# Turning each step's attention sums on VectorE straight from their PSUM bank, without ScalarE's copy

## The diff under test

ScalarE no longer copies the sums, and the tile `o_sb` is gone. For the first 15 steps VectorE's transpose reads `o_ps` itself. In VectorE's order it now stands where the step's last product stands in TensorE's order, behind the last row-maximum piece ahead of that product, and waits for the product; before, it stood a slot later, among the side work. TensorE's first product of the next step waits for the transpose. The reciprocals stay in their slot.

```diff
-    DVE_SIDE[O_SLOT[s] + 1] += [("DT", s), ("R", s)]
+    DVE_SIDE[O_SLOT[s] + 1].append(("R", s))
...
-        o_sb = sb("o_sb", [P, 2, HALF])
...
                     if s:
-                        pe.wait_ge(o_copied, s)
+                        pe.wait_ge(o_turned, s)
...
-                    if n == STEPS - 1:
-                        dve.wait_ge(pv_done, GROUPS[name[2]][2] + 1)
-                        sums = sums_of(name[2])[:, cols]
-                    else:
-                        dve.wait_ge(o_copied, n + 1)
-                        sums = o_sb[:, n % 2, cols]
-                    nc.vector.transpose(o_t[:, n % 2, cols], sums).then_inc(o_turned, 1)
+                    dve.wait_ge(pv_done, (GROUPS[name[2]][2] if n == STEPS - 1 else FIRST[n + 1] - 1) + 1)
+                    nc.vector.transpose(o_t[:, n % 2, cols], sums_of(group(name))[:, cols]).then_inc(o_turned, 1)
...
                 between = list(between)
-                for op in [op for op in ops if op in SA_AT]:
-                    taken(op)
-                    if between:
-                        side(between.pop(0))
+                for op in ops:
+                    if op in SA_AT:
+                        taken(op)
+                        if between:
+                            side(between.pop(0))
+                    elif op[0] == "PV" and op[1] + 1 in FIRST[1:STEPS]:
+
+                        side(("DT", FIRST.index(op[1] + 1) - 1))
                 for name in between:
                     side(name)
...
-            def copy_sums(s):
-
-                act.wait_ge(pv_done, FIRST[s + 1])
-                if s >= 2:
-                    act.wait_ge(o_turned, s - 1)
-                nc.scalar.copy(o_sb[:, s % 2, :], o_ps[:, :]).then_inc(o_copied, 1)
...
                 for h in range(R):
-                    if h == R - 1 and z in O_SLOT[:STEPS - 1]:
-                        copy_sums(O_SLOT.index(z))
                     unit = R * z + h
```

More of the change, by code:

```diff
@@ L457, in build @@
         pv_done = sem("pv_done")
-        o_copied = sem("o_copied")
         o_turned = sem("o_turned")
```

## The computation

```python
xn = _layernorm(x, axis=-1)
# attention
q = _apply_rope((xn @ wq).reshape(b, s, 32, 16).transpose(0, 2, 1, 3), cos, sin)
k = _apply_rope((xn @ wk).reshape(b, s, 8, 16).transpose(0, 2, 1, 3), cos, sin)
v = (xn @ wv).reshape(b, s, 8, 16).transpose(0, 2, 1, 3)
k, v = jnp.repeat(k, 4, axis=1), jnp.repeat(v, 4, axis=1)
scores = jnp.einsum('bhqd,bhkd->bhqk', q, k) / HEAD_DIM ** 0.5
probs = jax.nn.softmax(jnp.where(causal, scores, -jnp.inf), axis=-1)
out = jnp.einsum('bhqk,bhkd->bhqd', probs, v)
s = out.transpose(0, 2, 1, 3).reshape(b, s, DIM) @ wo
# gate and result
g = silu(jnp.einsum('bsi,oi->bso', xn, weight * scale_weight[:, None]) + bias)
return x + s * g
```

## Baseline

| | before |
|---|---|
| median time, us | 324.9 |
| the profiled execution: time, us | 325.44 |
| its span (slowest core, core 2), us | 323.5 |
| spans of the 8 cores, us | 318.3 to 323.5 |
| TensorE busy, us (share) | 305.0 (94%) |
| VectorE busy, us (share) | 244.0 (75%) |
| ScalarE busy, us (share) | 196.0 (61%) |
| GpSimd busy, us (share) | 127.4 (39%) |
| chain that ended last: TensorE, VectorE, ScalarE | 74%, 8%, 5% |

### Profiler output for the unedited kernel

One profiled execution on the slowest core, in us unless ns is written; L12 is line 12 of the kernel. 1 busy time (PEld: TensorE's weight loads), 2 busy tenths in 40 slices (PEclk: granted clock), 3 DMA queues, 4 the chain that ended last, 5 costly groups with the idle time before them and its releaser, 6 DMA issues.

```text
span 323.5 us, 13847 instructions; the slowest of 8 cores (318.3 to 323.5 us)
## 1 busy us (share of the span) xinstructions
PE 305.0 (94%) x6063; PEld 182.0 (56%) x6063; DVE 244.0 (75%) x457; ACT 196.0 (61%) x434; POOL 127.4 (39%) x200
## 2 busy tenths in 40 slices
PE   6899987999999999999989999999999999999994
PEld 6875432766656776555547555555465555644560
DVE  4568974857897868989998877879989999920235
ACT  2114022736577658665785665676878888798940
POOL 5200969255567796532322033124122221214243
PEclk9799998999999999999999999999999999999999
DMA  7984597925103440650301004004020020000003
GB/s 162 306 269 118 128 155 146 212 51 115 56 12 80 126 99 4 170 131 4 85 2 32 26 3 118 3 5 117 2 56 3 12 48 4 4 2 2 2 2 133
DMA packets 17506, 24.28 MB, mean 75 GB/s; under 512 B 5294, under 2 KB 11302, under 8 KB 17318
## 3 DMA queue, kind: packets, MB, share of 16 engines
q1 hardware_dynamic: 16486, 22.22, 27.7%
q10 hardware_dynamic: 960, 1.18, 1.3%
HBM read 17.16 MB, written 6.03 MB: 72 GB/s over the span
## 4 chain that ended last, share of the span: by engine, by line
PE 74%; DVE 8%; DMA 6%; ACT 5%; issue 3%; SPq 2%; POOL 1%; DVEq 0%; ACTq 0%
PE st L923 18%; PE pp L765 18%; PE o_ps L956 16%; PE pp L872 13%; DVE mp L987 5%; ACT probs L1223 4%; PE pp L771 3%; DMA bias_bc<-bias 2%; DMA w_qk<-wqk 2%; PE pp L881 2%; PE pp L812 1%; PE pp L900 1%; DMA k_parts<-parts 1%; DVE y_f L1079 1%; PE pp L951 1%
## 5 line engine op out<-in xcount | busy, mean ns | idle before, releaser
L1223 ACT ACTIVATE probs<-st 128x512 f32<-128x512 f32 (+3 forms) x384 | 167.9, 495 | 75.7 <-PE st L923 73.9
L987 DVE TENSOR_REDUCE mp<-pp 128x1 f32<-128x512 f32 (+10 forms) x297 | 172.5, 625 | 30.5 <-PE pp L881 20.2
L923 PE MATMUL st<-q_stack,k_stack 99*32 99x512 bf16 (+14 forms) x1536 | 132.1, 312 | 3.0 <-ACT probs L1223 2.3
L872 PE MATMUL pp<-k_stack,q_stack 96*32 96x512 bf16 (+15 forms) x1432 | 114.7, 314 | 2.3 <-DVE mp L987 1.6
L1308 POOL TENSOR_SCALAR_AFFINE_SELECT probs<-probs 128x512 f32<-128x512 f32 x64 | 41.3, 645 | 106.0 <-ACT probs L1223 105.6
L923 PEld LDWEIGHTS st<-q_stack,k_stack 99*32 99x32 bf16 x1536 | 56.1, 96 | 41.9 <-ACT probs L1223 20.4
L956 PE MATMUL o_ps<-probs,v_ones 128*32 128x512 f32 (+3 forms) x704 | 77.4, 483 | 0.1
L872 PEld LDWEIGHTS pp<-k_stack,q_stack 96*32 96x32 bf16 x1432 | 51.8, 96 | 43.1 <-issue 20.7
L881 PE MATMUL pp<-k_stack,q_stack 128*32 128x32 bf16 (+1 forms) x980 | 48.6, 187 | 2.1 <-issue 2.1
L881 PEld LDWEIGHTS pp<-k_stack,q_stack 128*32 128x32 bf16 x980 | 34.2, 97 | 14.6 <-issue 10.3
L765 PE MATMUL pp<-w_f,xn_T 128*32 128x512 f32 x256 | 33.9, 609 | 1.6 <-DVE y_f L1079 1.4
(11 more groups left out here) (89 smaller groups left out, 268.2 us busy)
## 6 DMA issues: line engine op xcount, KB each, us to landing
q_stack<-q_parts SPq DMA_DIRECT2D x15, 192.0 KB, 4.2
q_parts<-parts SPq DMA_DIRECT2D x9, 256.0 KB, 4.4
x_t<-x SPq DMA_DIRECT2D x8, 256.0 KB, 6.9
out<-x_t SPq DMA_DIRECT2D x8, 256.0 KB, 2.2
q_stack<-q_parts SPq DMA_DIRECT2D x15, 128.0 KB, 3.9
w_qk<-wqk SPq DMA_DIRECT2D x5, 256.0 KB, 9.2
cos_sin<-rope_q SPq DMA_DIRECT2D x2, 512.0 KB, 6.9
w_f<-wf SPq DMA_DIRECT2D x1, 1024.0 KB, 11.9
```

The costliest lines, as they stand in the source:

```text
L872: mm = nc.tensor.matmul(to[rows, 0:own], q_stack[0:DATA_ROWS, n % QBUF, mine], k_stack[0:DATA_ROWS, first // HALF, g, start:start + own], ...
L923: mm = nc.tensor.matmul(st[rows, unit % ST_BANKS, a[j]:b[j]], k_stack[0:ROWS, kt // HT, s % KV, keys_of_strip(kt, j)], q_stack[0:ROWS, s % ...
L987: nc.vector.tensor_reduce(mp[:, n % 2, 0 if edge else 1, block:block + count], got[:, 0:count * width].rearrange("p (b k) -> p b k", b=cou ...
L1223: nc.scalar.activation(probs[:, z % PBUF, h, 0:n], st[:, unit % ST_BANKS, 0:n], ACT.Exp).then_inc(exp_done, 1)
```

## On the chip

New time over old: 0.9945, so faster.

The kernel after takes 323.46 us (median of 35 runs) where the kernel before takes 325.4 us (34 runs): ratio 0.9945, 95% interval 0.9927 to 0.9962. That is 1.8 us less (0.0055 x 325.4), with an interval from 1.2 to 2.4 us.

What follows compares the result with a forecast made beforehand. TensorE was taken to bound the kernel; 2.2 us of idle time gone, part coming back as waits, left net 1.4 us off 324.9 us, so 323.5 us, between 321.0 and 326.5.

Steps and rivals of the forecast that it cites:

- TensorE bounds the kernel, and that ScalarE matters only where its lag reaches it: Whole kernel: TensorE busy 305.0 of 323.5 us, its matmuls idle for ScalarE's exponentials only 2.3 us, in 5 places.
- about 5 idle times of 0.43 us go, 2.2 us: Step boundaries, mostly in the second half: TensorE's idle time behind the exponentials goes, about 5 times 0.43, 2.2 us.
- 0.8 us come back because VectorE's pieces free their banks later: VectorE's pieces behind the transpose get banks 0.7 us later; part of 2.2 us returns as waits, net 1.4 us.
- the transpose would end ahead of the first product with 0.25 to 0.7 us to spare: At the examined boundary: transpose from about 229.3 to 230.0, ahead of the product at 230.68 or 230.25.
- The boundary that the forecast was worked out on: Boundary between two steps: last product ends at 228.79, copy runs 229.30 to 229.90, TensorE idles 0.43 us.
- at worst the product waits 0.4 us at each of 15 boundaries: Step boundaries: VectorE later at most, first product waits about 0.4 us each, 329.5 us; slower by over 2%: 4%.
- transposes from PSUM take as long as from SBUF: VectorE's 15 transposes of 0.701 us, now reading PSUM instead of SBUF, were counted at the same length.
- The net, 1.4 us less: Whole kernel: 2.2 us of idle time gone, part back as waits elsewhere, net 1.4 us.

## Looking back

### Why the prediction was right, and where not

The main cause of the measured outcome (ratio 0.9945, 1.8 us less) is that ScalarE's copy of the sums no longer stands ahead of the slot's fourth exponential. That exponential frees the bank for the next slot's third scores, and at the boundaries that waited these stand directly ahead of the next step's first product. With a copy of the same size put back in that place, read by nobody, the kernel took 0.9989 of the time before; with the kernel before left whole but for the copy moved behind the fourth exponential, 0.9952. TensorE's matmuls waited for exponentials 2.3 us before, 2.4 us with the idle copy ahead, 0.8 us after and 0.7 us with the copy moved behind. Turning the sums straight from PSUM wasn't needed for the gain. In the stretch from GpSimd's first mask of step 7 to that of step 15, which repeats within 0.02 us, the sum is 0.94 us less: the idle copy moved from ahead of the fourth exponential to behind it gives 1.01 us, leaving it out 0.33 us more, and the new hand-over itself costs 0.40 us.

- **That TensorE bounds the kernel, and that ScalarE matters only where its lag reaches it: right.** ScalarE gave up 6.5 us of busy time and the kernel 1.8 us.
- **That about 5 idle times of 0.43 us go, 2.2 us: the mechanism was right, the term mis-sized.** Five waits of 2.3 us became two of 0.8 us, so 1.5 us went. Only four of the five stood at a boundary between steps (0.98, 0.43, 0.42 and 0.30 us); the fifth, 0.20 us, stood inside a step and stayed. The longest, from step 7 to 8, shrank to 0.59 us only; there a tanh of 0.64 us also stands ahead of the fourth exponential, and no run tells what it costs. The Trainium skill, "Perfetto Trace Analysis", section "Optimizing Scalar/DVE Operations", says that where ScalarE or VectorE isn't saturated but causes bubbles on other engines, breaking up instructions may let work complete sooner. The case here is a close one: ScalarE at 61%, bubbles on TensorE, and it was enough to change the order of two instructions; no run here broke one up.
- **That 0.8 us come back because VectorE's pieces free their banks later: the sum was about right, and this was one of two causes.** The pieces' banks did come free later from step 2 to 3 and from 5 to 6, where their weight loads waited 1.6 and 0.6 us for VectorE in place of 0.9 and 0.3 us, and every core lost 0.22 and 0.15 us; the total of these waits hides it (13.3 to 13.5 us on the slowest cores). The other cause stood at nothing in the forecast's sum: two waits of the next step's first product, 0.52 us and 0.35 us, behind steps 10 and 12.
- **That the transpose would end ahead of the first product with 0.25 to 0.7 us to spare, with the combining of the maxima behind it: this step failed.** The prediction took the reduction that ends just ahead of the combining (the combining starts at 230.02 in the kernel before) for one that would follow the transpose. It belongs to the piece that stands ahead of the last product; VectorE reads it about 1 us after TensorE has made it. After, the combining runs at 226.77, the transpose at 226.87, and the product waits. From the last product's start to the next step's first product it takes 2.53 us there, where it took 2.28 us before; with the idle copy put back on ScalarE it takes 2.54 us, so it is the transpose that sets it now. From step 10 to 11 the kernel after is 0.24 us slower than before. The boundary that the forecast was worked out on is a losing one, and the next one (11 to 12, 0.47 us faster) is what the forecast had described.
- **That at worst the product waits 0.4 us at each of 15 boundaries: the size was right, the number not.** It happened at 2, with 0.52 and 0.35 us.
- **That transposes from PSUM take as long as from SBUF: right,** 706 against 701 ns.
- **The net, 1.4 us less, against 1.8 us measured (1.2 to 2.4).** 0.94 us of it is shown, between step 7 and step 15, on every core; against it stand the 0.37 us that the intervals from step 2 to 3 and 5 to 6 lose. So the places where all cores repeat give 0.57 us net, and that the forecast of 1.4 us lies near 1.8 us isn't owed to the sizes of its terms: it is in part luck. The remaining 0.7 to 1.8 us, by the interval, lies in the rest ahead of step 7 or in the run's ends, where the cores scatter by 3 us; with the change in steps 0 to 6 alone the time was 0.9989 of before (0.9964 to 1.0014). Where it comes from isn't settled.

### What to carry to other kernels

When two engines hand banks round in a ring, find for each instruction of the slower partner which bank it frees and what stands behind the waiting instruction in the other engine's order; a side instruction goes ahead of the one whose release is covered by other work, and moving it can be worth as much as removing it. Before an instruction is put "behind the last piece" of an engine that lags, read from the trace which piece the engine is at when the event comes, not which piece stands beside it in the order. Where single cores scatter by more than the effect, a pair of marks inside the steady part, compared on all cores, shows a tenth of a microsecond that the total time hides.

### What the runs showed of the hardware that was not expected

ScalarE's copy of 128x512 fp32 took 586 ns from PSUM and 610 to 619 ns from SBUF (the idle copies, medians of two kernels), so reading the matmul's bank was the cheaper of the two. VectorE's transpose of the same size took 706 ns from PSUM and 701 ns from SBUF. The stretch of 156 us from step 7 to step 15 agreed within 0.25 us over the 8 cores of each kernel, and within 0.02 us in the mean between two profiles of the same kernel.
